# Loads of a column phase issued one by one beside its column groups

**Profile.** The page is one execution under the profiler, slowest core; times in us unless marked ns, Lnnn a source line. Parts: engine busy times, 40 slices in busy tenths (PEclk is TensorE's granted clock), DMA queues, the critical chain, the costliest instruction groups (busy, mean ns, idle before and its releaser), DMA issues.

```text
span 814.3 us, 42184 instructions
## 1 busy us (share of the span) xinstructions
PE 697.2 (86%) x18448; PEld 644.8 (79%) x18448; DVE 535.6 (66%) x801; ACT 393.1 (48%) x673; POOL 519.0 (64%) x456
## 2 busy tenths in 40 slices
PE   7367999779997899959899598987999869998997
PEld 3367989778897888949888598876988759997987
DVE  5464966467775667647666576654866448676978
ACT  6253953249332783327633376333853339433930
POOL 2264877548675687737766477663876639776843
PEclk9677999999999999988999889997999989999999
DMA  7994059960799409991298904998059880699037
GB/s 170 220 323 100 4 190 331 294 142 4 268 304 296 90 28 352 269 287 23 89 353 237 275 5 145 320 278 212 4 183 341 254 178 3 255 338 229 4 133 282
DMA packets 78566, 159.08 MB, mean 195 GB/s; under 512 B 42048, under 2 KB 43072, under 8 KB 76224
## 3 DMA queue, kind: packets, MB, share of 16 engines
q1 hardware_dynamic: 78408, 156.59, 62.2%
HBM read 87.22 MB, written 69.34 MB: 192 GB/s over the span
## 4 chain that ended last, share of the span: by engine, by line
PE 43%; issue 17%; POOL 10%; DMA 10%; DVE 7%; SPq 6%; ACT 5%; ACTq 0%; DVEq 0%; POOLq 0%
PE PB L694 13%; PE PA L644 11%; PE PB L662 10%; PE PA L681 10%; DMA X<-in_x_dram 9%; POOL WA L204 6%; ACT X L422 5%; DVE OUT L555 3%; POOL WB L212 3%; SPq L247 2%; DVE WB L212 2%; POOL WB L204 2%; SPq L238 1%; SPq L252 1%; SPq L243 1%
## 5 line engine op out<-in xcount | busy, mean ns | idle before, releaser
L412 ACT ACTIVATE Y<-PA 128x512 f32<-128x512 f32 (+1 forms) x256 | 146.4, 630 | 286.5 <-PE PA L644 286.5
L422 ACT ACTIVATE X<-PA 64x512 f32 (+3 forms) x384 | 232.9, 607 | 96.5 <-PE PA L681 87.5
L555 DVE TENSOR_TENSOR OUT<-PB,X 128x512 f32<-128x512 f32 x256 | 173.3, 685 | 143.4 <-PE PB L694 100.1
L694 PE MATMUL PB<-Y,WB 128*128 128x128 f32 x2048 | 265.2, 281 | 2.0 <-issue 1.7
L694 PEld LDWEIGHTS PB<-Y,WB 128*128 128x128 f32 x2048 | 241.3, 188 | 12.3 <-issue 3.4
L542 DVE TENSOR_TENSOR Y<-PB,Y 128x512 f32 (+1 forms) x256 | 164.4, 686 | 110.2 <-PE PB L662 104.3
L212 POOL TENSOR_TENSOR WB<-RT,mask 128x512 f32<-128x512 f32 x128 | 159.1, 1243 | 100.0 <-PE PB L694 96.9
L644 PE MATMUL PA<-X,WA 64*64 64x64 f32 x8192 | 165.1, 231 | 55.2 <-DMA X<-in_x_dram 27.1
L644 PEld LDWEIGHTS PA<-X,WA 64*64 64x64 f32 x8192 | 145.6, 142 | 75.4 <-issue 32.9
L204 POOL TENSOR_TENSOR WA<-RS,mask 128x512 f32<-128x512 f32 x128 | 133.9, 1046 | 100.3 <-PE PA L681 69.2
L662 PE MATMUL PB<-X,WB 64*64 64x128 f32 x4096 | 173.4, 289 | 24.5 <-issue 19.1
(11 more groups left out here) (30 smaller groups left out, 48.6 us busy)
## 6 DMA issues: line engine op xcount, KB each, us to landing
X<-in_x_dram SPq DMA_DIRECT2D x128, 512.0 KB, 6.1
out_dram<-OUT SPq DMA_DIRECT2D x128, 512.0 KB, 4.4
RT<-products SPq DMA_DIRECT2D x120, 128.0 KB, 7.6
products<-PROD SPq DMA_DIRECT2D x16, 128.0 KB, 7.3
Y<-in_right_dram SPq DMA_DIRECT2D x8, 128.0 KB, 8.2
X<-in_right_dram SPq DMA_DIRECT2D x8, 128.0 KB, 11.5
RT<-products SPq DMA_DIRECT2D x8, 96.0 KB, 4.6
QP<-in_rows_dram SPq DMA_DIRECT2D x8, 80.0 KB, 3.5
```

The costliest lines, as they stand in the source:

```text
L412: nc.scalar.activation(rows_of(Y, k, j)[:, :, WIDE * h:WIDE * (h + 1), :].rearrange("q a s c -> q a c s"), PA[HALVES * (j % RING) + h][:, ...
L422: nc.scalar.activation(columns_of(block_of(X, k), dst, WIDE * i + NARROW * g), by_columns(PA[HALVES * (g % RING) + i][src, :]), ACT.Copy). ...
L555: nc.vector.tensor_tensor(rows(OUT[:, o % OUT_SLOTS]), PB[g % SLOTS][:, :].rearrange("q (a c s) -> q a c s", a=FEW2, c=PAIR), rows(rows_of ...
L694: last = nc.tensor.matmul(PB[g % SLOTS][:, COLS * r:COLS * (r + 1)], WB[:, g % SLOTS, P * r:P * (r + 1)], rows_of(Y, k, t2_chunk(o))[:, (i ...
```

**Timings so far.**

| what | value |
|---|---|
| median of 3 runs | 823.38 us (822.82 to 827.3) |
| the profiled execution | 816.05 us, its span 814.3 us |
| mean granted TensorE clock | 0.946 of full speed |
| TensorE busy | 697.2 us (86%) |
| VectorE / ScalarE / GpSimd busy | 535.6 / 393.1 / 519.0 us |
| queue q1 (data): share of 16 DMA engines | 62.2%, 156.59 MB in 78408 packets |
| queue q8 (instructions) | 1.3%, 2.39 MB in 146 packets |

**Computes.**

```python
def layer(x, w, qw1, qw2, kw1, kw2, qdd, kdd):       # x: [B, G, M, T, S], M = 16
    wI = w + jnp.eye(w.shape[-1], dtype=w.dtype)
    ret = jnp.einsum('BGMTS,GMN->BGNTS', x, wI)
    hq = jnp.einsum('BGMTS,BTGIM->BGITS', x, qw1)
    ret = ret + jnp.einsum('BGITS,BTGIM->BGMTS', hq, qw2)
    hk = jnp.einsum('BGMTS,BSGIM->BGITS', x, kw1)
    ret = ret + jnp.einsum('BGITS,BSGIM->BGMTS', hk, kw2)
    ret = ret + x * qdd.transpose(0, 2, 3, 1)[:, :, :, :, None]
    return ret + x * kdd.transpose(0, 2, 3, 1)[:, :, :, None, :]
```

**Modification.** SyncE's part of the column phase is rewritten. The RT loads of layer 1 are issued one at a time beside column groups 0 to 7, those of layer 0 beside groups 5 to 12, and the three chunks of X beside groups 9, 11 and 13. Each of these groups waits until the adds of the group before are done (group 0: until the adds of the last row phase are done). The bytes, the places and the signals stay the same, as do the programs of the other engines and the row phase.

```diff
+RT0_FROM = 5
+X_AT = (9, 11, 13)
...
+            def load_part(place, l, p, first_row, rows, signal):
+                sp.dma_start(RT[CH * p:CH * (p + 1), l, first_row:first_row + rows].rearrange("q t n -> q (t n)"),
+                             products[bass.ds(place, 1), :, first_row:first_row + rows]
+                             .rearrange("b c t n -> (b c) (t n)")).then_inc(signal, DMA)
...
             def s_phase(k, more):
-                if more:
-                    if not first(k):
-                        sp.wait_ge(b_done, s1_done(k))
-                    else:
-                        sp.wait_ge(rs1_done, len(KR1))
-                    for j in range(SLACK):
-                        load_x(k + 1, j)
+
                 sp.wait_ge(prod_stored, DMA * LAYERS * (k + 1))
                 if first(k):
+
                     sp.wait_ge(right_done, UNITS)
                     sp.wait_ge(rs1_done, len(KR1))
                 else:
 
                     for made in (wb_even, wb_odd):
                         sp.wait_ge(made, wb_made(t2_groups(k - 1) + T2_GROUPS))
-                load_rows(LAYERS * k + 1, 1, 0, ROWS, rt_loaded[1])
-                if more:
-
-                    sp.wait_ge(wa_ready, s2_groups(k))
-                    load_rows(LAYERS * k, 0, 0, ROWS, rt_loaded[0])
+
+                sp.wait_ge(wa_ready, s2_groups(k))
+                for g in range(GROUPS):
+                    rt1, rt0 = g < EIGHTHS, more and RT0_FROM <= g < RT0_FROM + EIGHTHS
+                    slack = more and g in X_AT
+                    if g and (rt1 or rt0 or slack):
+                        sp.wait_ge(b_done, s1_done(k) + S1_ADDS * g)
+                    elif not g and not first(k):
+                        sp.wait_ge(b_done, t2_done(k - 1) + T2_GROUPS)
+                    if rt1:
+                        load_part(LAYERS * k + 1, 1, g, 0, ROWS, rt_loaded[1])
+                    if rt0:
+                        load_part(LAYERS * k, 0, g - RT0_FROM, 0, ROWS, rt_loaded[0])
+                    if slack:
+                        load_x(k + 1, X_AT.index(g))
```

More of the change, by code:

```diff
@@ L247, in store_products @@
                 sp.dma_start(products[bass.ds(place, 1)].rearrange("b c t n -> (b t) c n"), src).then_inc(signal, DMA)
+            def load_part(place, l, p, first_row, rows, signal):
+                sp.dma_start(RT[CH * p:CH * (p + 1), l, first_row:first_row + rows].rearrange("q t n -> q (t n)"),
+                             products[bass.ds(place, 1), :, first_row:first_row + rows]
+                             .rearrange("b c t n -> (b c) (t n)")).then_inc(signal, DMA)
             def load_rows(place, l, first_row, rows, signal):
-                src = products[bass.ds(place, 1), :, first_row:first_row + rows].rearrange("b c t n -> (b c) (t n)")
                 for p in range(EIGHTHS):
-                    sp.dma_start(RT[CH * p:CH * (p + 1), l, first_row:first_row + rows].rearrange("q t n -> q (t n)"),
-                                 src).then_inc(signal, DMA)
+                    load_part(place, l, p, first_row, rows, signal)
             def s_phase(k, more):
-                if more:
-                    if not first(k):
-                        sp.wait_ge(b_done, s1_done(k))
-                    else:
-                        sp.wait_ge(rs1_done, len(KR1))
-                    for j in range(SLACK):
-                        load_x(k + 1, j)
                 sp.wait_ge(prod_stored, DMA * LAYERS * (k + 1))
```

**Predicted.** TensorE, VectorE and ScalarE pace each other in the column phase, with the loss at its head. Stops 28, clock 16 and ragged work 6 us make 50: 823.4 - 50 = 773; predicted 775 us, 8 in 10 between 762 and 798.

**Effect.** Run time went down by 2.7%.

The changed kernel took 789.73 us, median of ten runs (784.23 to 799.42); beside it the kernel before took 824.94 us (806.32 to 834.52). The medians are 35 us apart. The ratio is 0.9733, with a 95% interval of 0.9661 to 0.9805, so 22 us. It is taken over undisturbed runs only, and of the widely scattered kernel before these were the three of 806 to 818 us, which is why it is smaller than the ratio of the medians (0.957). The two profiled executions, 816.05 and 792.35 us, differ by 23.7 us, and that is the difference which the traces can be asked about. What makes the kernel before scatter over 28 us wasn't looked into, so the gain is known only as 22 to 35 us.

A forecast was written before the change was run, and what follows sets the result against it.

The forecast's parts named there:

- The cause: Head of the column phase: TensorE's 5 to 6 us stops are its own instructions, queued behind a 3.6 MB load burst.
- The stops: Column phases: of 39.3 us unexplained waits, about 1.7 us stays in each of seven blocks, about 28 us goes.
- The clock: Column phases after a stop: granted clock of 0.52 costs 2.6 us a block, 16 us for six blocks.
- Ragged work on either side of a stop: Column phases: work starts raggedly around each stop, perhaps 1 us a block, 6 us together.
- The way to slower: Row phases: late loads land 2 us late in seven blocks while the stops stay, 837 us; slower by over 0.5%: 0.03.

**Why the prediction was right in kind and too large.**

The forecast was 775 us, 50 us less than before. The change brought 22 us by the ratio, 23.7 by the two profiled executions and 35 by the medians. What failed is the size of the terms, above all what was to be left of TensorE's unexplained waits.

**The cause: right, and shown.** The forecast was that the unexplained stops of TensorE, 5 to 6 us at the head of a column phase, were its own instructions queued behind a burst of 3.6 MB of loads (3.67 counted out): three chunks of X and sixteen parts of RT, the matrices of the rows. Removing those stops is the main cause of the measured gain. In the column phases of blocks 1 to 6 the unexplained waits fell by 14.2 us and the busy time of TensorE, through the clock, by 9.8 us, together the 23.9 us gained there; the longest wait fell from 6.5 to 1.7 us. With the loads cut to few bytes, copies from DRAM to DRAM that nobody waits for brought stops of up to 4.7 us back and cost 31 us (766.75 to 798.09 us). And the stops stand after the same matmuls in kernels with different loads, at multiples of the 126 matmuls that one packet of instructions holds, and end 1.3 to 1.7 us after such a packet has landed.

**The stops: the term that was mis-sized.** The sum took 39.3 us of unexplained waits in all column phases, left 1.7 us to each of seven blocks as in the last block, and counted 28 us as gained (by its own numbers 27.4). The gain was 10.5 us: 28.8 us remained. The last block was the wrong model of a spread phase. It loads 1 MB in one go and then has idle DMA engines; the changed kernel carries 3.67 MB through the phase. In it TensorE waits 35 times for at most 1.7 us, 31 of them at the places where it needs a new packet of instructions. With the loads cut to few bytes the waits were 10.4 us, close to the 12 us that the forecast left over, so the missing 18 us are the spread loads' own. The premise that failed is that a fetch with at most a chunk in front of it costs next to nothing.

**The clock: right in kind, too large by half.** It was put at 16 us for six blocks, from one window of 116 matmuls in 6 us against 207. In those blocks' column phases TensorE was busy for 9.8 us less with the same matmuls (over its busy time, one less the granted clock adds up to 18.9 us before and 7.3 after), in all eight in 11.0 us less (269.5 to 258.5), in the whole run in 13.0 us less. In the 6 us after each of the five long stops of the kernel before the granted clock was 0.52 to 0.72; the window chosen was the lowest. The link isn't strict: of the 17 stops of 2.5 us or more in all the runs, two, of 2.5 and 3.3 us, were followed by a clock of 1.00.

**Ragged work on either side of a stop: absent.** The 6 us of this term had no row under them. The two terms above, 14.2 and 9.8 us, already make up the 23.9 us, and TensorE's other waits in those phases are as they were (8.6 us before, 8.4 after).

**The whole lay near the bound.** Cutting the loads to few bytes shortened the six column phases by 43 us and the whole run by 56 us (822.64 to 766.75 us). A forecast of 50 us left nearly nothing for loads that still have to be made; in the six phases the change brought 23.9 of the 43 us.

**The way to slower did not come about.** Late loads missing their readers would have lengthened the row phases: they took 390.3 us in all, before 389.8.

**Which part did it.** With X put back at the head and only RT spread the kernel took 795.24 us, with RT back and only X spread 814.28, against 822.64 of the kernel before on the same chip. RT is the heavier part: an RT load of 128 KB landed after 7.6 us (median) in the kernel before, after 5.9 with only RT at the head, and after 3.2 in the changed kernel.

**What to carry to other kernels.**

An unrolled program is data too: where TensorE stands on "issue" without a semaphore, look whether the DMA engines are full and whether the stop falls at a fixed place of its program (here every 126 matmuls), before touching buffers or order. Spread what isn't urgent over the idle stretch of the engines (here the slow RT loads were worth 27 us, the fast chunks of X 8), and count on part of the waits coming back as short ones. To size such a gain, compare with a run that moves few bytes; a block with few loads isn't a model of a block with spread loads.

**What the runs showed of the hardware.**

- An instruction packet of 16 KB took 0.9 to 2.4 us by the traces, 1.0 in the median, and TensorE went on 1.3 to 1.7 us after its end. Within the column phases of blocks 1 to 6 the longest time from one such packet to the next was 6.4 to 9.8 us before, 5.2 to 6.2 us after, and 4.1 to 5.9 us with few bytes.
- The Trainium skill, page "DMA: Bandwidth & Descriptors", section "Queues, rings and completion order", says that each DMA engine takes packets from its queues in turn. By that rule one would not expect an instruction packet to wait long; the stops of up to 6.55 us in the kernel before show that it can. Which engine held a packet up, for how long it lay in a queue before its start, and whether the DRAM rather than the queues was the narrow place, wasn't read from the traces, so how the waiting comes about in detail stays open.
- Data that never comes near TensorE's operands can stop it: seven copies of 512 KB from DRAM to DRAM at the head of six column phases cost 31 us (766.75 to 798.09), 5 us a block.
